# Graph attention and a mixture of experts: the weights' maximum through DRAM, the adjacency penalty on GpSimd

## The diff under test

The reduction over partitions on GpSimd is taken out. SyncE stores the 128x3 maxima to DRAM, waits for that store, and loads all 384 numbers into every partition; VectorE reduces them. The scales are made later in VectorE's step, behind the attention. The penalty pass moves from VectorE to the start of GpSimd's step. On SyncE the store and the load stand ahead of the adjacency's load in every odd step.

```diff
+    wtop = nc.dram_tensor("wtop", [1, P * 3], F32).ap()
+        wtops = sb("wtops", [P, P, 3])
 # SyncE
+            def spread_wmax(it):
+                sp.wait_ge(wmax_ready, it + 1)
+                sp.dma_start(wtop.rearrange("a (p m) -> (a p) m", p=P), wmax[:]).then_inc(wtop_stored, 16)
+                wait_apart(sp, wtop_stored, 16 * it + 16)
+                after(sp, wmaxa_ready, it)
+                sp.dma_start(wtops[:].rearrange("p q m -> p (q m)"), wtop.to_broadcast([P, P * 3])).then_inc(wtop_loaded, 16)
...
+                if k % 2 == 1 and here.exists(NG):
+                    spread_wmax(here.pair)
                 if Group(q, k + 1).exists(NG):
                     load_adj(Group(q, k + 1))
 # GpSimd
+            def penalty(g):
+                p = g.slot2
+                wait_apart(pool, adj_loaded[p], 16 * (2 * g.q + g.pair_slot + 1))
+                v.tensor_scalar(adjs[p][:], adjs[p][:], 0.5, -NEG / SLOPE, ALU.is_le, ALU.mult).then_inc(pen_ready, 1)
-            def max_over_partitions(e):
-                wait_apart(pool, wmax_ready, e + 1)
-                v.partition_all_reduce(wmaxa[:], wmax[:], P, RMAX).then_inc(wmaxa_ready, 1)
...
+                if Group(q, k + 1).exists(NG):
+                    penalty(Group(q, k + 1))
                 if odd:
                     if last.exists(NG):
                         dispatch(last, 0, 2)
-                    if here.exists(NG):
-                        max_over_partitions(here.pair)
 # VectorE
-            def penalty(g):
-                p = g.slot2
-                dve.wait_ge(adj_loaded[p], 16 * (2 * g.q + g.pair_slot + 1))
-                v.tensor_scalar(adjs[p][:], adjs[p][:], 0.5, -NEG / SLOPE, ALU.is_le, ALU.mult).then_inc(pen_ready, 1)
...
                 dve.wait_ge(w_loaded, 48 * (it + 1))
-                if not (isinstance(it, int) and it == 0):
-                    dve.wait_ge(wmaxa_ready, it)
+                after(dve, wtop_stored, 16 * it)
                 v.tensor_reduce(wmax[:], wst[:], AX_X, ALU.max, apply_absolute_value=True).then_inc(wmax_ready, 1)
...
                 cw.begin(it)
+                dve.wait_ge(wtop_loaded, 16 * (it + 1))
+                v.tensor_reduce(wmaxa[:], wtops[:].rearrange("p q m -> p m q"), AX_X, ALU.max).then_inc(wmaxa_ready, 1)
                 dve.wait_ge(wmaxa_ready, it + 1)
...
                     residual(back, 0)
-                if odd and here.exists(NG):
-                    weights_scale(here.pair)
...
                     attention(here)
-                if front.exists(NG):
-                    penalty(front)
+                if odd and here.exists(NG):
+                    weights_scale(here.pair)
                 if back.exists(NG):
                     residual(back, 1)
```

More of the change, by code:

```diff
@@ L11 @@
 AX_X = mybir.AxisListType.X
-RMAX = bass.bass_isa.ReduceOp.max
 P = 128
@@ L321, in gat_moe_kernel @@
         wmaxa_ready = sem("wmaxa_ready")
+        wtop_stored = sem("wtop_stored")
+        wtop_loaded = sem("wtop_loaded")
         wscale_ready = sem("wscale_ready")
@@ L530, in dispatch @@
                                          oob_is_err=False).then_inc(scattered[2 * g.pair_slot + p], 16)
-            def max_over_partitions(e):
-                wait_apart(pool, wmax_ready, e + 1)
-                v.partition_all_reduce(wmaxa[:], wmax[:], P, RMAX).then_inc(wmaxa_ready, 1)
             pool.wait_ge(consts_ready, 4)
             def step(q, k):
-                front2, here, back = Group(q, k + 2), Group(q, k), Group(q, k - 1)
+                front2, back = Group(q, k + 2), Group(q, k - 1)
                 odd = k % 2 == 1
                 new, last = Group(q, k - 4), Group(q, k - 5) if odd else Group(q, k - 6)
+                if Group(q, k + 1).exists(NG):
+                    penalty(Group(q, k + 1))
                 if odd:
```

## What the kernel has to compute

```python
# attention over the graph
Wh = layernorm(x) @ W
e = leaky_relu(Wh @ a[:256] + swapaxes(Wh @ a[256:], 1, 2), 0.2)
attention = softmax(where(adj > 0.5, e, -9e15), axis=1)
x = x + elu(attention @ Wh)
# eight experts, the best two of each token, over xt = layernorm(x)
logits = xt @ Wg + bg
top_vals, top_idx = top_k(logits, 2)
gate_w = zeros.at[token, top_idx].add(softmax(top_vals))
for w1, w3, w2, g in experts:
    y = y + g * ((silu(xt @ w1) * (xt @ w3)) @ w2)
x = x + y
```

## Baseline

| what | us |
|---|---|
| time, median of 3 runs | 979.08 (977.85 to 980.16) |
| profiled execution, its own time | 975.99 |
| its span in the trace | 974.2 |
| busy: TensorE matmul, VectorE, GpSimd, ScalarE | 834.9, 625.1, 468.8, 386.6 |
| stretch 90 to 215 us: TensorE, VectorE, GpSimd, ScalarE busy of 125 | 90.66, 97.42, 64.29, 64.66 |
| stretch 375 to 975 us: TensorE, VectorE, GpSimd, ScalarE busy of 600 | 584.51, 360.01, 295.71, 218.59 |
| maximum per partition, VectorE, mean of 8 | 3.35 |
| reduction over the partitions, GpSimd, mean of 8 | 0.38 |

### Its profile

How to read it: one execution, slowest core, us unless ns; L and a number is a source line. 1 busy time by engine, 2 the same in 40 slices (tenths; PEclk the granted TensorE clock), 3 DMA queues, 4 the chain that set the end, 5 groups by cost and what they waited for, 6 DMA issues and landing times.

```text
span 974.2 us, 23623 instructions
## 1 busy us (share of the span) xinstructions
PE 834.9 (86%) x6634; PEld 722.4 (74%) x6635; DVE 625.1 (64%) x1802; ACT 386.6 (40%) x743; POOL 468.8 (48%) x475
## 2 busy tenths in 40 slices
PE   6769775776874609999999999999999999999993
PEld 5557564565653507999899989899899999899983
DVE  3788786696965665466665666666666656666662
ACT  2556544464543304333333333333333333333331
POOL 2011553655636576454545554544445445445544
PEclk9997877977867558999999999999999999999997
DMA  6043542554524355332332333333332333323210
GB/s 173 23 146 104 169 162 94 169 161 146 186 65 148 119 191 148 94 102 83 98 97 76 103 96 87 100 94 95 94 89 82 96 94 97 97 73 102 86 35 2
DMA packets 75420, 104.15 MB, mean 107 GB/s; under 512 B 18926, under 2 KB 57838, under 8 KB 75378
## 3 DMA queue, kind: packets, MB, share of 16 engines
q1 hardware_dynamic: 55026, 51.97, 19.3%
q0 software_dynamic: 19776, 50.63, 15.2%
q10 hardware_dynamic: 576, 1.07, 0.3%
HBM read 60.86 MB, written 46.44 MB: 110 GB/s over the span
## 4 chain that ended last, share of the span: by engine, by line
PE 63%; issue 11%; DVE 11%; POOL 5%; DMA 5%; ACT 2%; SPq 1%; DVEq 0%; POOLq 0%; ACTq 0%
PE bank L1348 12%; PE bank L1349 12%; PE bank L1350 12%; PE bank L1375 6%; PE bank L1376 6%; PE bank L1377 6%; PE bank L1336 3%; POOL disp L528 3%; DMA wst<-in_L_ffn_W_dram 3%; PE bank L1254 2%; DVE wmax L971 2%; DVE wall L990 2%; POOL rs L514 1%; DVE uu L872 1%; DVE st L819 1%
## 5 line engine op out<-in xcount | busy, mean ns | idle before, releaser
L1348 PE MATMUL bank<-rows,wall 128*128 128x256 f16 x1136 | 310.2, 273 | 0.0
L1349 PE MATMUL bank<-rows,wall 128*128 128x256 f16 x1136 | 310.1, 273 | 0.0
L1350 PE MATMUL bank<-rows,wall 128*128 128x256 f16 x1136 | 310.1, 273 | 0.0
L585 POOL DMA_INDIRECT out_dram<-xs,yidx x142 | 144.1, 1015 | 224.5 <-DVE xs L1144 203.2
L578 POOL DMA_INDIRECT xs<-out_dram,yidx x142 | 148.1, 1043 | 71.0 <-issue 41.1
L717 ACT ACTIVATE exh<-xs 128x512 f16<-128x512 f32 x142 | 89.4, 630 | 211.6 <-DVE xs L1129 211.6
L528 POOL DMA_INDIRECT disp<-rows,idx x128 | 134.4, 1050 | 51.2 <-issue 47.8
L1375 PE MATMUL bank<-wall,exh 128*128 x568 | 154.9, 273 | 0.0
L1376 PE MATMUL bank<-wall,exh 128*128 x568 | 154.9, 273 | 0.0
L1377 PE MATMUL bank<-wall,uu 128*128 x568 | 154.8, 273 | 0.0
L1129 DVE SCALAR_TENSOR_TENSOR xs<-bank,tsc,xs 128x512 f32<-128x512 f32 x142 | 106.4, 749 | 44.2 <-ACT xs L711 25.2
(11 more groups left out here) (179 smaller groups left out, 1153.7 us busy)
## 6 DMA issues: line engine op xcount, KB each, us to landing
wst<-in_L_ffn_W_dram SPq DMA_DIRECT2D x24, 512.0 KB
x1s<-disp SPq DMA_DIRECT2D x36, 260.0 KB
whs<-disp SPq DMA_DIRECT2D x35, 260.0 KB, 2.9
xs<-in_x_dram SPq DMA_DIRECT2D x16, 512.0 KB, 5.2
out_dram<-x1s SPq DMA_DIRECT2D x16, 512.0 KB, 4.7
xs<-out_dram,yidx POOLq DMA_INDIRECT x142, 2.8
out_dram<-xs,yidx POOLq DMA_INDIRECT x142
adjs<-in_adj_dram SPq DMA_DIRECT2D x16, 128.0 KB, 6.2
```

The source lines that it names most:

```text
L585: v.indirect_dma_start(out_rows, bass.IndirectOffsetOnAxis(ap=yidx[t % 4][:, j:j + 1], axis=0), yr[t % 2][:, j, :], None, bounds_check=T - ...
L1348: v.matmul(dst, hi, xhi[s][:, k, :], start=(k == 0), stop=False)
L1349: v.matmul(dst, hi, xlo[s][:, k, :], start=False, stop=False)
L1350: last = v.matmul(dst, lo, xhi[s][:, k, :], start=False, stop=(k == KD - 1))
```

## Timing with the edit

The edit saved 3.8% of the run time.

The changed kernel takes 941.31 us (939.48 to 942.37) against 979.37 us before, a ratio of 0.9616 with a 95% interval of 0.9595 to 0.9636: 38 us faster.

The account below looks back on a forecast made before the run. The prediction took VectorE, waiting for GpSimd's maximum, to set the first stage's pace. Its terms, 46 + 3 + 11 - 15 - 3, gave 42 us faster, 937 us, with a range of 920 to 957 us.

Parts of the forecast that it names:

- VectorE is the engine that the others follow: First stage, one pair of groups taking some 40 us: VectorE sets the pace and stands still once per pair for GpSimd's maximum.
- 46 us from the wait for the maximum: VectorE's wait for GpSimd's maximum over partitions, 46.1 us over eight pairs, was to go with the reduction.
- 11 from the powers: GpSimd's unreleased time ahead of the powers, 44.0 us over six, was to go, winning 11 us.
- sum of 42 us: All terms together, 46 + 3 + 11 - 15 - 3, were to make the kernel 42 us faster.
- 15 us of waits for the trip through DRAM: Store and load take 6 to 9 us; 1 to 3 us per pair stay as a wait, some 15 us in all.
- The cover: With the scale behind the attention, about 5.5 us of VectorE work were to cover the trip through DRAM.
- 3 us won on VectorE: Per pair the extra reduction costs VectorE about 0.4 us and two penalty passes of 0.42 us leave: 3 us won.
- 1.2 us for a penalty pass on GpSimd: A penalty pass on GpSimd, four times the elements of a 0.29 us select, was estimated at about 1.2 us.
- 3 us for the late adjacency: Adjacency load behind the store on SyncE delays GpSimd's scatters in odd steps; powers come only just in time, 3 us lost.

## Afterwards

### Why the forecast of 937 us was right in its time, and wrong about the engine that set it

The main cause of the 38 us: GpSimd was the full engine of most of the first stage, and the change took 13.7 of 40.4 us out of its list per pair; 4.0 us of penalty passes came in. Each pair made it change to the reduction over partitions and back to the power, with a gap of 6.0 us ahead of the reduction's 0.38 us and one of 7.7 us ahead of the power. Each gap opens with two instructions named MODIFY_POOL_CONFIG in GpSimd's queue, 32 in the eight pairs, and the changed kernel has none there. With a second reduction put straight behind the first the kernel took 980.8 us, and only the first had a gap and these instructions, so the gap belongs to the change of kind. With the reduction gone no power has such a gap, and the pair goes from 40.2 to 40.4 us down to 36.0 in the trace (from the maximum at 131.55 to the next at 167.54). The Trainium skill's page GPSIMD Engine Reference, section 2.1 Instruction dispatch, says that the first call of freshly loaded code on GpSimd costs about 6 us that no instruction of the profile shows. The gaps here agree in size ahead of the reduction; they come back at every change, and ahead of the power they are 1 to 1.7 us longer.

Point by point:

- "VectorE is the engine that the others follow": wrong, and the step that failed. VectorE was busy 31 of 40 us, GpSimd 22, and I took the busier one. But the gaps are not counted as busy. Two runs show it. With only the penalty pass moved to GpSimd, which takes work off VectorE, the kernel took 1000.1 us, and the pairs in which GpSimd is full grew from 40.2 to 40.4 us to 43.5 to 45.4. The other moved the reduction ahead of two scatters and the scale behind the attention, and left the reduction on GpSimd: VectorE's wait for the maximum fell from 46.1 to 12.8 us, as low as in the changed kernel, and the time only to 972.1 us, 5 us less than the kernel before took beside it.
- 46 us from the wait for the maximum, 11 from the powers: both gaps were seen and both did go, but they were booked as waits of VectorE with different worth. They are one thing, time in GpSimd's list. That the sum of 42 us came out so near to 38 is in good part luck: once GpSimd was relieved, the next bound stood close by. VectorE is then busy for 31 of 36 us per pair, GpSimd waits for others, and taking VectorE's last waits for the maximum away gives 10 us more; so it is VectorE's waits that count now. That its list as a whole sets the pair is not shown: with the penalty pass back on VectorE, 0.84 us more per pair, the three pairs from 140 to 246 us took 35.2 to 35.8 us, no longer than the 35.4 to 36.0 of the changed kernel.
- 15 us of waits for the trip through DRAM: right, 12.0 us of waits for the load, with 2.0 to 4.2 us for the store and 3.3 to 4.7 for the load. Without the trip (the maximum over partitions left out) the kernel took 931.2 us, 10 us less, so the term was real. The cover was taken as 5.5 us, which is what the trace before has from the end of the maximum to the scale's old place; at the new one 7.8 us passed in the pair shown. The term leaned on the scale's new place: with the scale back ahead of the attention the time was 957.4 us.
- 3 us won on VectorE: not seen. The new reduction takes 0.66 us and not 0.4, and VectorE's busy time rose from 625.1 to 628.9 us.
- 1.2 us for a penalty pass on GpSimd, estimated from a select: it takes 2.00 us, where VectorE took 0.42. On the full GpSimd of the kernel before that move alone cost 21 us. In the changed kernel there is room for it.
- 3 us for the late adjacency: nothing. GpSimd waits 56.4 us for it; with 31.5 us of wait instead the time was 943.0 us, the same within the interval.

So of the two halves of the change, the way through memory is the gain: with it alone the kernel took 946.1 us. What the penalty's move adds beside it, some 5 us, is not clear of the noise: the two intervals, 0.9632 to 0.9691 and 0.9595 to 0.9636 of the time before, overlap a little. With TensorE spreading the maxima it added nothing: 929.9 us with the pass on GpSimd, 929.4 on VectorE.

What stays open: what GpSimd does in the 6 to 7.7 us of a change of kind, for which no trace here has an event; whether the pass costs VectorE some 5 us beside the way through DRAM, where it costs nothing beside TensorE (in the traces the whole difference stands ahead of the fourth maximum, at 139.7 us against 131.6, and from there to the eighth both kernels take 140 to 141 us); and what sets the pair of 33 to 35 us when the maxima go through TensorE. There VectorE waits 10.1 us in all for the weights' load, which no run changed.

### What to carry to other kernels

An engine that looks half idle may be full: follow its timeline through one period. If none of its idle time was ended by another engine, its list is likely the bound, and the waits of the busier engines are only where they line up behind it. A run that adds a known time to that list tells. Then shortening one wait moves it to the next instruction, and only what leaves the full engine's list counts. For three numbers per partition a transpose, a small reduction and a product on an engine that is there anyway beat both the reduction on GpSimd and the way through DRAM: 930 us against 979 and 941.

### What the runs showed of the hardware

- A change of kind on GpSimd cost 5.8 to 6.1 us ahead of a reduction over partitions (in six of the eight pairs; ahead of the first two stood 10.7 and 11.3 us of idle time, of which the trace does not say how much was the gap) and 6.9 to 7.7 us ahead of the power that follows it. Two MODIFY_POOL_CONFIG stood in GpSimd's queue at each change. Scatters in between pay nothing: 0.2 us ahead of the first one behind the reduction.
- The 0.38 us of the reduction over partitions were the least of what it cost on GpSimd; by the measured times of this kernel, 979 us against 930, it stood better on TensorE and VectorE. The Trainium skill's page GPSIMD Engine Reference, section 4.1 Engine selection, gives a reduction along the partitions to GpSimd; here the measurement says otherwise.
- A pass of two operations over 64x512 float32 took 2.00 us on GpSimd (mean of 16) and 0.42 on VectorE.
- A store of 1.5 KB took 2.0 to 4.2 us to land (median 2.9), and the load of 196 KB behind it 3.3 to 4.7 (median 4.3), where loads of 260 KB took 3.0: the size said little about the time.
